# One scan of 1024 columns per step in the first layer's selective scan, with PSUM shared out differently

## The edit

On VectorE the two half scans of a step become one of 1024 columns, issued after both drives; delta of the next step is issued after the first half's drive and times_c instead of first. In PSUM q_a is held twice (2 x 1024 columns) and q_dt once. So TensorE's matmuls for step i wait for delta of step i-1 (before: i-2), and they are issued after the spreads. On ScalarE one decay activation of 1024 columns takes the place of two of 512, and it is issued ahead of the next softplus instead of behind it. The waits and the reload of a0 are counted anew to match.

```diff
--- before.py
+++ after.py
@@ -845,9 +845,9 @@
         ds = m.sb("b_ds", [P, K4])
         dsum = m.sb("b_dsum", [P, 1])
         sp_l, dl, u, h, g = ([m.sb(f"b_{n}{s}", [P, TC]) for s in range(2)] for n in ("l", "dl", "u", "h", "g"))
-        q_dt = [m.ps(f"b_qdt{s}", [P, TC]) for s in range(2)]
+        q_dt = m.ps("b_qdt", [P, TC])
         q_b, q_c = m.ps("b_qb", [P, CH]), m.ps("b_qc", [P, CH])
-        q_a = m.ps("b_qa", [P, 2, CH])
+        q_a = [m.ps(f"b_qa{s}", [P, TC]) for s in range(2)]
         (bc_loaded, w_loaded, a_loaded, z_loaded, y_begun, a_exp, a_ready, d_ready, dt_mm, b_mm, c_mm, absd, expd,
          lnd, delta, da_ready, u_ready, driven, scanned, read, added, merged, y_stored) = (
             m.sem(f"b_{n}") for n in (
@@ -913,7 +913,7 @@
 
             def reload(j):
 
-                for used, per_step, load in ((dt_mm, 1, load_w), (da_ready, 2, load_a), (u_ready, 1, load_z)):
+                for used, per_step, load in ((dt_mm, 1, load_w), (da_ready, 1, load_a), (u_ready, 1, load_z)):
                     sp.wait_ge(used, per_step * (j * n) + LEAD)
                     sp.nop(nofuse=True)
                     load(j)
@@ -954,9 +954,9 @@
                 if first:
                     pe.wait_ge(dt_loaded[k], 64)
 
-                pe.wait_ge(delta, freed(i))
+                pe.wait_ge(delta, freed(i, 1))
                 for v in range(TC // CH):
-                    last = nc.tensor.matmul(by_column(q_dt[s][:, v * CH:v * CH + CH], col), wdt[:, k, :],
+                    last = nc.tensor.matmul(by_column(q_dt[:, v * CH:v * CH + CH], col), wdt[:, k, :],
                                             seen(dtx[k][:], col, piece, TC // CH, v), start=True, stop=True)
                 last.then_inc(dt_mm, 1)
 
@@ -972,15 +972,15 @@
             def turn(j, more):
 
                 for st in range(n + 1):
-                    if st + 2 < n:
-                        dt_of(j, st + 2)
-                    elif more and st < n:
-                        dt_of(j + 1, st + 2 - n)
                     for o in range(2):
                         if st < n:
                             spread(j, st, o, q_b, 0, driven, b_mm)
                         if st > 0:
                             spread(j, st - 1, o, q_c, K4, read, c_mm)
+                    if st + 2 < n:
+                        dt_of(j, st + 2)
+                    elif more and st < n:
+                        dt_of(j + 1, st + 2 - n)
 
             dt_of(0, 0)
             dt_of(0, 1)
@@ -1003,16 +1003,6 @@
             act.dma_start(ds[:], D["l0_Ds"][0]).then_inc(a_loaded, 16)
             with act.Fori(0, J) as j:
                 for st in range(n + 1):
-                    if st < n:
-
-                        i, s = j * n + st, st % 2
-                        act.wait_ge(dt_mm, done(i))
-                        act.wait_ge(delta, freed(i))
-                        nc.scalar.activation(sp_l[s][:], q_dt[s][:], ACT.Abs).then_inc(absd, 1)
-                        act.wait_ge(absd, done(i))
-                        nc.scalar.activation(sp_l[s][:], sp_l[s][:], ACT.Exp, scale=-1.0).then_inc(expd, 1)
-                        act.wait_ge(expd, done(i))
-                        nc.scalar.activation(sp_l[s][:], sp_l[s][:], ACT.Ln, bias=G["eps"][:, 2:3]).then_inc(lnd, 1)
                     if st > 0:
                         if st == 1:
                             act.wait_ge(a_loaded, 32 * j + 32)
@@ -1020,12 +1010,20 @@
                             act.wait_ge(a_ready, j + 1)
                         i, s = j * n + st - 1, (st - 1) % 2
                         act.wait_ge(delta, done(i))
-                        k, back = steps[st - 1][0], steps[st - 1][2]
-                        for o, v in in_order(back):
-
-                            act.wait_ge(scanned, half(i - 1, o))
-                            nc.scalar.activation(q_a[:, o, :], dl[s][:, v * CH:v * CH + CH], ACT.Exp,
-                                                 scale=a0[:, k:k + 1]).then_inc(da_ready, 1)
+                        k = steps[st - 1][0]
+
+                        act.wait_ge(scanned, freed(i))
+                        nc.scalar.activation(q_a[s][:], dl[s][:], ACT.Exp, scale=a0[:, k:k + 1]).then_inc(da_ready, 1)
+                    if st < n:
+
+                        i, s = j * n + st, st % 2
+                        act.wait_ge(dt_mm, done(i))
+                        act.wait_ge(delta, freed(i))
+                        nc.scalar.activation(sp_l[s][:], q_dt[:], ACT.Abs).then_inc(absd, 1)
+                        act.wait_ge(absd, done(i))
+                        nc.scalar.activation(sp_l[s][:], sp_l[s][:], ACT.Exp, scale=-1.0).then_inc(expd, 1)
+                        act.wait_ge(expd, done(i))
+                        nc.scalar.activation(sp_l[s][:], sp_l[s][:], ACT.Ln, bias=G["eps"][:, 2:3]).then_inc(lnd, 1)
                     if NTC <= st < 2 * NTC:
 
                         if st == NTC:
@@ -1042,9 +1040,9 @@
             def delta_of(i, s):
                 dve.wait_ge(lnd, done(i))
 
-                dve.wait_ge(da_ready, half(i - 2, 1))
+                dve.wait_ge(da_ready, freed(i))
                 dve.wait_ge(u_ready, freed(i))
-                nc.vector.scalar_tensor_tensor(dl[s][:], q_dt[s][:], 0.0, sp_l[s][:], ALU.max, ALU.add).then_inc(delta, 1)
+                nc.vector.scalar_tensor_tensor(dl[s][:], q_dt[:], 0.0, sp_l[s][:], ALU.max, ALU.add).then_inc(delta, 1)
 
             def drive(i, s, o, v):
                 part = slice(v * CH, v * CH + CH)
@@ -1052,27 +1050,23 @@
                 dve.wait_ge(b_mm, half(i, o))
                 nc.vector.tensor_tensor(u[s][:, part], u[s][:, part], q_b[:], ALU.mult).then_inc(driven, 1)
 
-            def scan(i, s, o, v, back, first):
+            def scan(i, s, back, first):
                 way = slice(None, None, -1) if back else slice(None)
-                part = slice(v * CH, v * CH + CH)
-                dve.wait_ge(driven, half(i, o))
-                dve.wait_ge(da_ready, half(i, o))
-
-                dve.wait_ge(scanned, half(i, o) - 1)
+                dve.wait_ge(driven, half(i, 1))
+                dve.wait_ge(da_ready, done(i))
+
+                dve.wait_ge(scanned, done(i - 1))
 
                 dve.wait_ge(read, half(i - 2, 1))
-                if o == 0:
-                    carried = 0.0 if first else h[1 - s][:, 0:1] if back else h[1 - s][:, TC - 1:TC]
-                else:
-                    carried = h[s][:, CH:CH + 1] if back else h[s][:, CH - 1:CH]
-                nc.vector.tensor_tensor_scan(h[s][:, part][:, way], q_a[:, o, way], u[s][:, part][:, way], carried,
+                carried = 0.0 if first else h[1 - s][:, 0:1] if back else h[1 - s][:, TC - 1:TC]
+                nc.vector.tensor_tensor_scan(h[s][:, way], q_a[s][:, way], u[s][:, way], carried,
                                              ALU.mult, ALU.add).then_inc(scanned, 1)
 
             def times_c(j, st, o):
                 i, s, piece = j * n + st, st % 2, steps[st][3]
                 v = in_order(steps[st][2])[o][1]
                 part = slice(v * CH, v * CH + CH)
-                dve.wait_ge(scanned, half(i, o))
+                dve.wait_ge(scanned, done(i))
                 dve.wait_ge(c_mm, half(i, o))
                 if st < NTC:
 
@@ -1093,13 +1087,13 @@
                 for st in range(n):
 
                     i, s = j * n + st, st % 2
-                    if st + 1 < n or more:
-                        delta_of(i + 1, 1 - s)
                     for o, v in in_order(steps[st][2]):
                         drive(i, s, o, v)
                         if st > 0:
                             times_c(j, st - 1, o)
-                        scan(i, s, o, v, steps[st][2], steps[st][4])
+                        if o == 0 and (st + 1 < n or more):
+                            delta_of(i + 1, 1 - s)
+                    scan(i, s, steps[st][2], steps[st][4])
                 for o in range(2):
                     times_c(j, n - 1, o)
 
@@ -1128,7 +1122,7 @@
                         i, s = j * n + st, st % 2
                         k, col, back, piece, first = steps[st]
                         pool.wait_ge(delta, done(i))
-                        pool.wait_ge(scanned, half(i - 2, 1))
+                        pool.wait_ge(scanned, freed(i))
                         nc.gpsimd.tensor_tensor(by_column(u[s][:], col), by_column(dl[s][:], col),
                                                 seen(z[:], col, piece), ALU.mult).then_inc(u_ready, 1)
                     if st - 2 >= NTC:
```

## The program it belongs to

```python
dts = jnp.einsum('bkrl,kdr->bkdl', dts_r, dt_projs_weight)
delta = jax.nn.softplus(dts + dt_projs_bias[None, :, :, None])
dA = jnp.exp(delta[..., None] * A[None, :, :, None, :])
dBu = delta[..., None] * Bt[:, :, None] * xs[..., None]
# combine: (a1 * a2, b1 * a2 + b2), that is h = dA * h + dBu along the sequence
_, hs = jax.lax.associative_scan(combine, (dA, dBu), axis=3)
y = jnp.einsum('bkdln,bkln->bkdl', hs, Ct) + Ds.reshape(K, D_INNER)[None, :, :, None] * xs
```

## The kernel as it stood

| | before |
|---|---|
| time, median of 3 runs | 1723.23 us (1716.86 to 1728.1) |
| time of the profiled execution | 1725.15 us |
| span in the profile | 1723.4 us |
| DVE busy, whole span | 1295.8 us, 75% |
| ACT busy, whole span | 1169.0 us, 68% |
| POOL busy, whole span | 964.0 us, 56% |
| 350 to 455 us: PE, DVE, ACT, POOL busy | 67.66, 94.36, 71.69, 79.65 of 105.00 us |
| granted TensorE clock, 245 to 570 us | 0.50 of full speed (1.2 GHz) |
| ACT b_qa idle for DVE b_h, 245 to 570 us | 78.5 us |
| POOL b_u idle for DVE b_dl, 245 to 570 us | 46.7 us |
| DVE b_u idle for POOL b_u, 245 to 570 us | 22.7 us |

### One profiled run, no edit

How to read it: one execution, slowest core, us unless ns; L and a number is a source line. 1 busy time by engine, 2 the same in 40 slices (tenths; PEclk the granted TensorE clock), 3 DMA queues, 4 the chain that set the end, 5 groups by cost and what they waited for, 6 DMA issues and landing times. The chain is left out here.

```text
span 1723.4 us, 15970 instructions
## 1 busy us (share of the span) xinstructions
PE 1308.8 (76%) x3822; PEld 439.7 (26%) x3822; DVE 1295.8 (75%) x1358; ACT 1169.0 (68%) x1791; POOL 964.0 (56%) x507
## 2 busy tenths in 40 slices
PE   3999928566484378764789988888888888774996
PEld 2343301101010155541222222222222222111563
DVE  1455539879698267750399999999999999993675
ACT  2566338668586167764888888888888888740554
POOL 4100016958869433212788888998888888960000
PEclk9999955555555599987688798888888888655897
DMA  5343240020200323311777777777777777633562
GB/s 144 97 127 109 71 134 24 2 98 0 100 0 0 104 66 95 95 52 54 185 173 168 180 165 169 167 171 173 177 174 172 177 176 165 152 79 85 122 169 72
DMA packets 137305, 200.02 MB, mean 116 GB/s; under 512 B 27387, under 2 KB 69629, under 8 KB 136450
## 3 DMA queue, kind: packets, MB, share of 16 engines
q1 hardware_dynamic: 135380, 196.53, 46.0%
q10 hardware_dynamic: 1854, 2.70, 0.6%
HBM read 145.55 MB, written 53.63 MB: 116 GB/s over the span
## 5 line engine op out<-in xcount | busy, mean ns | idle before, releaser
L1775 DVE TENSOR_TENSOR_SCAN m_h<-m_qa,m_state,m_ub 128x512 f32<-128x512 f32 x384 | 463.9, 1262 | 14.5 <-POOL m_ub L1387 10.3
L1387 POOL TENSOR_TENSOR m_ub<-m_dlb,m_bt 128x1536 f32<-128x1536 f32 x128 | 438.4, 3444 | 15.2 <-DVE m_h L1775 11.4
L1736 ACT ACTIVATE m_qa<-m_dlb,k_a 128x512 f32<-128x512 f32 x384 | 253.9, 682 | 87.6 <-DVE m_h L1775 86.3
L1132 POOL TENSOR_TENSOR b_u<-b_dl,b_z 128x1024 f32<-128x1024 f32 x48 | 125.8, 2623 | 245.1 <-DMA b_z<-scratch_z 198.5
L1589 PE MATMUL m_qc<-m_bcr,k_selc 32*128 32x512 f32 x256 | 163.0, 720 | 101.1 <-DVE m_g L1786 101.0
L1786 DVE TENSOR_TENSOR m_g<-m_h,m_qc 128x1536 f32<-128x1536 f32 x128 | 221.6, 1732 | 11.6 <-issue 5.9
L1606 PE MATMUL m_qy<-m_g,k_seld 128*32 128x512 f32 x768 | 175.6, 769 | 0.0
L969 PE MATMUL b_qb<-b_bc,k_pack_sel 96*128 96x512 bf16 x96 | 78.6, 819 | 108.0 <-DVE b_u L1053 108.0
L1027 ACT ACTIVATE b_qa<-b_dl,b_a 128x512 f32<-128x512 f32 x96 | 65.5, 684 | 91.3 <-DVE b_h L1068 78.5
L1532 PE MATMUL m_qf<-m_cva,k_conv 113*96 113x504 f32 (+1 forms) x192 | 106.5, 699 | 19.9 <-DMA m_cvb<-scratch_xpad 19.9
L1068 DVE TENSOR_TENSOR_SCAN b_h<-b_qa,b_h,b_u 128x512 f32<-128x512 f32 x84 | 107.1, 1276 | 0.1
(11 more groups left out here) (185 smaller groups left out, 2637.3 us busy)
## 6 DMA issues: line engine op xcount, KB each, us to landing
m_dlb<-scratch_dldu SPq DMA_DIRECT2D x128, 384.0 KB, 10.2
m_bt<-scratch_brow SPq DMA_DIRECT2D x128, 256.0 KB, 5.9
scratch_dldu<-m_dldu SPq DMA_DIRECT2D x32, 384.0 KB, 3.2
scratch_z<-a_z SPq DMA_DIRECT2D x24, 256.0 KB, 5.9
b_z<-scratch_z SPq DMA_DIRECT2D x3, 2048.0 KB, 8.8
scratch_y<-b_yrow SPq DMA_DIRECT2D x12, 512.0 KB, 2.9
c_y<-scratch_y SPq DMA_DIRECT2D x16, 384.0 KB, 3.4
scratch_gate<-m_gt SPq DMA_DIRECT2D x32, 192.0 KB, 3.6
```

What stands on the lines that cost most here:

```text
L1132: nc.gpsimd.tensor_tensor(by_column(u[s][:], col), by_column(dl[s][:], col), seen(z[:], col, piece), ALU.mult).then_inc(u_ready, 1)
L1387: nc.gpsimd.tensor_tensor(ub[k % 3][:], dlb[u % 2][:, J:2 * J, :], bcast(bt[u % 2][:, n, :], J), ALU.mult).then_inc(ub_ready, 1)
L1736: nc.scalar.activation(q_a[:, j, :], dlb[u % 2][:, j, :], ACT.Exp, scale=G["a1"][:, j, n:n + 1]).then_inc(da, 1)
L1775: nc.vector.tensor_tensor_scan(h[k % 3][:, j, :], q_a[:, j, :], ub[k % 3][:, j, :], state[:, k % NS, j:j + 1], ALU.mult, ALU.add).then_inc ...
```

## Forecast, written ahead of the run

VectorE set the pace before; with one q_dt slot a closed loop would bound column steps. About 20 us there, none by row and about 8 at borders sum to +28 us: 1751 us, 1733 to 1770 in 8 cases of 10.

## Timing with the edit

The edit cost 0.56% of the run time.

| | before | after |
|---|---|---|
| time, median (15 runs of each, on the same chips) | 1722.92 us (1716.86 to 1728.1) | 1732.74 us (1728.23 to 1741.98) |
| ratio after to before | | 1.0056, 95% interval 1.004 to 1.0072 |
| time of the profiled execution | 1725.15 us | 1729.76 us |
| span in the profile | 1723.4 us | 1728.0 us |
| DVE, ACT, POOL busy | 1295.8, 1169.0, 964.0 us | 1291.0, 1163.6, 964.0 us |

The change makes the kernel slower by 9.8 us, 0.56%. In the two profiled executions the scan phase ends 8.55 us later, which is close to the whole loss; the span grows by only 4.6 us, since the phases behind it, which the change does not touch, were 3.95 us shorter in the execution profiled after.

The account below looks back on a forecast made before the run.

Parts of the forecast that it names:

- The loop in the column steps: Column steps: single q_dt closes a loop of 6.7 us against 5.87, 0.85 us times 24 steps, about 20 us slower.
- four handovers: Handovers between engines in the column-step loop of delta, matmuls and Abs to Ln: about 0.35 us for all four.
- The row steps: Steps by row: matmul pair 1.06 us, decay activation about 1.1 us ahead of Abs, loop 5.9 us, so no change.
- The estimate of 0.1 to 0.15 us saved per scan: VectorE: one double-width scan saves a start and carry, some 5 to 7 us over 48 steps if VectorE still set pace.
- The borders of the turns: Borders of the three turns: weights, decay constants and z reloaded with less run-ahead, 2 to 4 us each, about 8 us.
- The strongest case against the forecast: Matmuls and handovers overlap more, the loop falls to VectorE's pace, saved start and carry show: about 1717 us; no separate chance.
- The merge steps: Four merge steps of a turn, where GpSimd has a 2.86 us merge more to do: they stay at the same length.

## Afterwards

### Why the prediction was right in direction and wrong in size

**The main cause.** The one slot of q_dt closes a loop through three engines in the column steps: delta on VectorE reads the slot free, TensorE's two matmuls fill it, ScalarE makes Abs, Exp and Ln of it, and only then can the next delta run. The loop is 6.52 us where VectorE's own work was 5.87. The slot alone, with half scans and with the matmuls and delta at their new places in the orders, took the kernel to 1737.49 us from 1723.0; and when the changed kernel's column matmuls were shortened from 1.88 to 1.03 us a pair, it fell from 1732.74 to 1716.5 us, while the kernel before did not move (1723.8). The forecast named this loop. It gave 1751 us, 28 us more than before, and the kernel took 1732.74, 9.8 us more than before and just under the lower end of the range. Three of its terms were mis-sized. The figures below are differences over the three turns in the profiled executions, where the phase as a whole became 8.55 us longer.

- **The loop in the column steps, forecast +20 us, measured +12.9.** The durations were right (delta 1.22, matmuls 1.88, Abs to the end of Ln 3.29 us), but four handovers were put at 0.35 us, and the timeline after shows three outside of these durations, 0.12 us in all: 0.05 from delta to the matmuls, 0.04 on to Abs, 0.03 from Ln to delta. That makes 6.51 instead of 6.7. And the loop was charged to all 24 column steps. Eight deltas a turn have only seven distances, the first of them is part of the turn's start, and six per turn, 18 in all, are whole loops of 6.52: 18 x 0.65 us is 11.7. The first distance between scans of each turn is 6.81 to 6.86 us and not 6.52, which adds 0.9. (The two deltas from which the forecast read 5.87 us, at 402.24 and 408.11, are the first two of the row steps; the column ones lie as far apart.)
- **The row steps, forecast no change, measured -1.3 us.** The loop was put at 5.9 us there; it is no longer than VectorE's work, which the long scan shortens: 5.76 us against 5.87. The estimate of 0.1 to 0.15 us saved per scan was right (two half scans take 2.38 us from start to start, the long one 2.25); it was booked as lost in all steps and was lost only where the loop or GpSimd sets the pace.
- **The borders of the turns, forecast +8 us, measured about -3 with the merge steps and the start.** This is the step that failed most, by 11 us, or 9 without the start of the phase, which is not shown to be of the change. The forecast charged 8 us for reloads of weights, decay constants and z with less run-ahead. There are only two reloads between three turns, and around them, in the windows 340 to 372 and 450 to 485 us, the trace lists no wait of an engine for a transfer, before or after. It also overlooked that the kernel before had a wait at the border that the change removes. Before, VectorE stands for 3.97 us at each border:

```profile
345.70 0.69 ACT L1027 ACTIVATE b_qa<-b_dl,b_a 128x512 f32<-128x512 f32 x1 [1.68 <-DVE b_h L1068]
346.32 1.00 ACT L1011 ACTIVATE b_l<-b_qdt 128x1024 f32<-128x1024 f32 x1
...
348.45 1.15 ACT L1015 ACTIVATE b_l<-b_l,k_pack_norm 128x1024 f32<-128x1024 f32 x1
...
349.63 1.23 DVE L1047 SCALAR_TENSOR_TENSOR b_dl<-b_qdt,b_l 128x1024 f32<-128x1024 f32 x1 [3.97 <-ACT b_l L1015]
```

These are rows of the kernel before. At the border, and only there, the softplus that VectorE needs next stands behind the last step's decay in ScalarE's order; the decay waits for a half scan to free its slot, and VectorE issues delta ahead of everything else of the last step. After, the decay waits for no scan of the step before, and delta stands behind the first drive, the product of u and B:

```profile
344.96 1.12 ACT L1016 ACTIVATE b_qa<-b_dl,b_a 128x1024 f32<-128x1024 f32 x1 [3.25 <-DVE b_dl L1045]
346.98 1.02 ACT L1022 ACTIVATE b_l<-b_qdt 128x1024 f32<-128x1024 f32 x1 [0.90 <-PE b_qdt L959]
...
349.12 1.15 ACT L1026 ACTIVATE b_l<-b_l,k_pack_norm 128x1024 f32<-128x1024 f32 x1
350.30 1.23 DVE L1045 SCALAR_TENSOR_TENSOR b_dl<-b_qdt,b_l 128x1024 f32<-128x1024 f32 x1 [0.74 <-ACT b_l L1026]
```

The wait is 0.74 us, and the distance between the last two scans of a turn falls from 9.95 to 6.60 us, twice. With one long scan, delta in the middle and two slots of q_dt, but one slot for the decay and ScalarE's old order, it was 9.13 us and the wait 3.28:

```profile
347.32 1.12 ACT L1026 ACTIVATE b_qa<-b_dl,b_a 128x1024 f32<-128x1024 f32 x1 [6.53 <-DVE b_h L1062]
348.38 1.00 ACT L1011 ACTIVATE b_l<-b_qdt 128x1024 f32<-128x1024 f32 x1
...
351.68 1.23 DVE L1045 SCALAR_TENSOR_TENSOR b_dl<-b_qdt,b_l 128x1024 f32<-128x1024 f32 x1 [3.28 <-ACT b_l L1015]
```

With half scans, delta in the middle and one slot of q_dt it was 8.76 us and the wait 2.79. So of the 3.35 us that each border gains there, 2.2 to 2.5 came only with the second decay slot and ScalarE's new order, not with the long scan; the slot and the order were not run apart.

Two small losses stand against this, and neither is a wait for a reload. From the last scan of a turn to the first of the next it takes 1.15 and 1.27 us more. Most of that is delta: before, it ran while VectorE waited for GpSimd's product anyway; after, it stands behind the first drive, where nothing hides it. These rows are of the kernel before:

```profile
357.96 1.23 DVE L1047 SCALAR_TENSOR_TENSOR b_dl<-b_qdt,b_l 128x1024 f32<-128x1024 f32 x1 [0.15 <-issue]
363.10 0.69 DVE L1053 TENSOR_TENSOR b_u<-b_u,b_qb 128x512 f32<-128x512 f32 x1 [3.91 <-POOL b_u L1132]
...
365.86 1.28 DVE L1068 TENSOR_TENSOR_SCAN b_h<-b_qa,b_h,b_u 128x512 f32<-128x512 f32 x1
```

And these of the kernel after:

```profile
362.68 0.69 DVE L1051 TENSOR_TENSOR b_u<-b_u,b_qb 128x512 f32<-128x512 f32 x1 [5.28 <-POOL b_u L1126]
363.29 1.22 DVE L1045 SCALAR_TENSOR_TENSOR b_dl<-b_qdt,b_l 128x1024 f32<-128x1024 f32 x1
...
365.32 2.29 DVE L1062 TENSOR_TENSOR_SCAN b_h<-b_qa,b_u 128x1024 f32<-128x1024 f32 x1
```

From the first drive to the end of the turn's first scan that is 4.89 us against 3.95. The other loss, about 1 us a turn, lies at the entry to the merge steps, told below.

**The other side.** The strongest case against the forecast was that the loop would fall to VectorE's pace, with about 1717 us. The changed kernel with short column matmuls comes to that pace by another way, and it took 1716.5 us. There the steps did fall to 5.77 us; with the real read they did not. That the two times agree is partly luck: the forecast took its gain from the scans of all 48 steps, while in that kernel the shorter steps gave 2.6 us and the two borders, where the distance between the last two scans of a turn fell from 9.95 to 5.76 us, gave 8.4, and other stretches took 5.8 back. With the long scan, two slots of q_dt and one decay slot, the shorter steps alone gave no shorter time, 1724.25 us against 1723.61.

**The merge steps** stayed at GpSimd's length, as forecast: three distances a turn of 7.62 to 7.64 us after, 7.34 to 7.70 before. But the distance ahead of them grew from 5.87 to between 6.66 and 6.80 us, so that the four together take about 1 us more per turn. In all four kernels with delta between the drives this distance is 6.66 to 6.92 us, and in the three with delta first 5.87 to 6.02, so the loss goes with delta's place; why was not tested.

### What to carry to other kernels

Before a buffer goes from two slots to one, write down the loop that this closes, from the instruction that frees the slot through all engines back to it, and compare its length with the work of the engine that sets the pace; the slack of this kernel was there in row steps and lacking by 0.65 us in column steps. Count the loops that are closed, not the steps, take handovers from the distance of starts in the trace, and look in the trace before for waits that the change removes as well as for those that it makes. A reload with less run-ahead costs only where an engine comes to wait for it, and here none did. An instruction between two uses of a single-slot buffer may be what hides its refill, so whoever merges two instructions into one needs another to put in its place.

### What the runs showed of the hardware

A scan takes 1.276 us for 512 columns and 2.343 for 1024, so 2.08 ns for each further column, and from start to start 1.19 and 2.25 us. Merging two saves 0.13 us. A product of two tensors on VectorE takes 1.03 ns for each further column (0.678 us for 512, 1.732 for 1536 columns), half of it. The Trainium skill, "DVE: opcode table, instruction layouts, handler registers and perf-mode slots", section "6. Datapath and trigger behaviour", says that the built-in scan program "runs at half throughput", since it routes its result back to an earlier stage; the trace agrees with the half, 2.08 against 1.03 ns. A carry that is read from a tile instead of a constant adds 0.06 us (2.343 against 2.284 us).

Two matmuls of 512 bf16 columns took 1.88 us with a read of every 64th element and 1.03 us with a plain one, at the same granted clock of 0.50 (1.2 GHz). The Trainium skill, "SBUF — State Buffer", section "Door 1: The DMA port swizzle (why `[64,N]` ≈ `[32,N]`)", says that a read which leaves its 16-byte line at every access pays a penalty; here 128 bytes lie between elements, and the trace agrees, with a factor of about 1.8.
